# Expert routing of a two-layer kernel: statistics and gate rows taken from the attention stages, experts chosen batch by batch, the table loop in another order

## The diff under test

The layer-norm statistics of the first 24 tiles (`LAST`) are summed up on VectorE, and their roots taken on GpSimd, inside the attention stage; `route` does the last 8 tiles. Both gate matrices are fetched at the start of the first attention into `g.gw`. Experts are chosen for one batch (8 tiles) at a time: `choose(0)` to `choose(2)` stand between the tiles' normalisations, two tiles after their batch is complete, and `weigh` three tiles later; the logits use two PSUM banks in turn. The count of earlier tiles is a scan over the choices themselves, added in PSUM by a second matmul. In the table loop the two products of set i stand before `same_block(i + 1)`. Of the removed lines that stand in the kernel above, the whole-stage form of `choose` is left out here.

```diff
+    g.stat_tmp = mem.sb("stat_tmp", [P, 4, T])
+    g.stat_ve = mem.sb("stat_ve", [P, T])
+    g.gw = mem.sb("gate_rows", [P, 2, 2, E])
...
+def summarise(dve, g, run, t0, t1, twice):
+    seen = 7 * (run - 1)
+    tmp, ve = g.stat_tmp[:, :, t0:t1], g.stat_ve[:, t0:t1]
+    stats, steps = g.stats[:, t0:t1, :], g.stat_steps
...
+def roots(pool, g, run, t0, t1):
+    pool.wait_ge(g.stat_steps, 7 * run)
+    pool.tensor_tensor(g.rstd[:, t0:t1], g.stat_ve[:, t0:t1], g.neghalf[:, t0:t1], ALU.pow).then_inc(g.stat_roots, 1)
...
+            for i, gate in enumerate((a["routerT"], a["gate"])):
+                sp.dma_start(g.gw[:, i], gate.rearrange("(k p) e -> p k e", p=P)).then_inc(g.cleared, 16)
...
+            roots(pool, g, 2, 0, LAST)
...
+                if not more:
+                    dve.wait_ge(st_done, LAST)
+                    summarise(dve, g, 2, 0, LAST, False)
...
-            sp.dma_start(gw[:], gate.rearrange("(k p) e -> p k e", p=P)).then_inc(ld, 16)
...
-            pool.wait_ge(g.stat_steps, summed)
-            for t0, t1 in ((0, 4), (4, T)):
-                pool.tensor_tensor(g.rstd[:, t0:t1], stat_ve[:, t0:t1], g.neghalf[:, t0:t1], ALU.pow
-                                   ).then_inc(g.stat_roots, 1)
+            roots(pool, g, 3 + 2 * layer, LAST, T)
+            pool.memset(passed[:, 0, :], 0.0).then_inc(p_step, 1)
...
-            pe.wait_ge(ld, 16)
...
+                b, r = divmod(t, TB)
                 pe.wait_ge(ev, t + 1)
+                if b >= 2 and r == 0:
+                    pe.wait_ge(chosen, b - 1)
                 for k in range(2):
-                    last = pe.matmul(plg[:, t * E:(t + 1) * E], zTs[:, t % 2, k, :], gw[:, k, :],
+                    last = pe.matmul(plg[b % 2][:, r * E:(r + 1) * E], zTs[:, t % 2, k, :], gw[:, k, :],
                                      start=(k == 0), stop=(k == 1))
...
-            pe.wait_ge(v_step, CHOSEN)
-            sel = z[:, 1, :]
-            pe.matmul(prk[:, 0:T * E], upper[:], sel, start=True, stop=True)
-            pe.matmul(ptot[:, 0:T * E], g.ones[:], sel, start=True, stop=True).then_inc(rk_done, 1)
+            pe.wait_ge(p_step, 8)
+            pe.wait_ge(chosen, B)
+            pe.matmul(prk[:, 0:T * E], upper[:], lane_hot[0][:, 2:4, :].rearrange("p w n -> p (w n)"), start=True, stop=False)
+            pe.wait_ge(scanned, E)
+            pe.matmul(prk[:, 0:T * E], g.ones[:], passed[:, 0:T, :].rearrange("p t e -> p (t e)"), start=False, stop=True)
+            pe.matmul(ptot[:, 0:E], g.ones[:], passed[:, T, :], start=True, stop=True).then_inc(rk_done, 1)
...
+            def exponentials(b):
+                ts = slice(b * TB, (b + 1) * TB)
+                act.wait_ge(shifted, b + 1)
+                act.activation(ex[:, ts, :], l2[:, ts, :], ACT.Exp).then_inc(ex_done, 1)
+                act.activation(e1[:, ts], sm[:, ts], ACT.Exp).then_inc(ex_done, 1)
             for t in range(T):
                 copy_out(t)
                 token_high(t)
-            act.wait_ge(v_step, SHIFTED)
-            act.activation(ex, l2[:], ACT.Exp).then_inc(ex_done, 1)
-            act.activation(e1[:], sm[:], ACT.Exp).then_inc(ex_done, 1)
-            act.wait_ge(p_step, 7)
-            act.wait_ge(v_step, LANES)
+                if t >= TB and t % TB == AFTER + 2:
+                    exponentials(t // TB - 1)
+            exponentials(B - 1)
+            act.wait_ge(p_step, 8)
+            act.wait_ge(lanes_known, 1)
...
-            summarise(dve, g, stat_tmp, stat_ve, False)
-            dve.wait_ge(g.stat_roots, roots + 1)
+            n = [0]
+            def step(ins):
+                n[0] += 1
+                ins.then_inc(v_step, 1)
+                dve.wait_ge(v_step, n[0])
+            def choose(b):
+                ts = slice(b * TB, (b + 1) * TB)
+                dve.wait_ge(lg_done, (b + 1) * TB)
+                step(dve.tensor_copy(lg[:, ts, :].rearrange("p t e -> p (t e)"), plg[b % 2][:, 0:TB * E]))
+                for src, top, oh in ((lg, m0, oh0), (l2, m1, oh1)):
+                    step(dve.tensor_reduce(top[:, ts], src[:, ts, :], AX.X, ALU.max))
+                    step(dve.tensor_tensor(wk[:, ts, :], src[:, ts, :], over_e(top[:, ts], TB), ALU.is_equal))
+                    step(dve.tensor_tensor(wk2[:, ts, :], wk[:, ts, :], over_t(rev[:], TB), ALU.mult))
+                    step(dve.tensor_reduce(r0[:, ts], wk2[:, ts, :], AX.X, ALU.max))
+                    step(dve.tensor_tensor(oh[:, ts, :], over_t(rev[:], TB), over_e(r0[:, ts], TB), ALU.is_equal))
+                    if src is lg:
+                        step(dve.scalar_tensor_tensor(l2[:, ts, :], oh0[:, ts, :], MASKED, lg[:, ts, :],
+                                                      ALU.mult, ALU.add))
+                dve.tensor_tensor(wk[:, ts, :], oh0[:, ts, :], oh1[:, ts, :], ALU.add).then_inc(chosen, 1)
+                if b == B - 1:
+                    dve.wait_ge(chosen, B)
+                    for e in range(E):
+                        dve.tensor_tensor_scan(passed[:, 1:T + 1, e], g.ones[:, 0:T], wk[:, :, e], 0.0,
+                                               ALU.mult, ALU.add).then_inc(scanned, 1)
+                step(dve.tensor_tensor(l2[:, ts, :], lg[:, ts, :], over_e(m0[:, ts], TB), ALU.subtract))
+                dve.tensor_tensor(sm[:, ts], m1[:, ts], m0[:, ts], ALU.subtract).then_inc(shifted, 1)
+            def weigh(b):
+                ts = slice(b * TB, (b + 1) * TB)
+                dve.wait_ge(ex_done, 2 * b + 2)
+                step(dve.tensor_reduce(den[:, ts], ex[:, ts, :], AX.X, ALU.add))
+                step(dve.tensor_scalar(den[:, ts], den[:, ts], 1e-9, 1.0, ALU.mult, ALU.add))
+                step(dve.tensor_tensor(den[:, ts], den[:, ts], e1[:, ts], ALU.add))
+                step(dve.reciprocal(share[:, 0, ts], den[:, ts]))
+                step(dve.tensor_tensor(share[:, 1, ts], share[:, 0, ts], e1[:, ts], ALU.mult))
+            dve.wait_ge(g.stat_roots, 2 + 2 * layer)
             for t in range(R):
-                if t == 1:
-                    dve.wait_ge(g.stat_roots, roots + 2)
                 center(t)
             for t in range(T):
                 token_low(t)
                 if t + R < T:
                     dve.wait_ge(lo_done, t + 1)
+                    if t + R == LAST:
+                        dve.wait_ge(g.stat_roots, 3 + 2 * layer)
                     center(t + R)
...
+                if t == 1:
+                    summarise(dve, g, 3 + 2 * layer, LAST, T, False)
+                if t == 2:
+                    dve.wait_ge(p_step, 8)
+                if t >= TB and t % TB == AFTER:
+                    choose(t // TB - 1)
+                if t >= TB and t % TB == AFTER + 3:
+                    weigh(t // TB - 1)
+            choose(B - 1)
...
             dve.wait_ge(rk_done, 1)
-            dve.wait_ge(ex_done, 1)
-            step(dve.tensor_reduce(den[:], ex, AX.X, ALU.add))
-            tot = ptot[:, 0:T * E].rearrange("p (t e) -> p t e", e=E)
-            step(dve.tensor_copy(ex, tot))
-            step(dve.tensor_scalar(wk2, ex, 0.0, 1.0, ALU.mult, ALU.add))
-            for e in range(E):
-                last = dve.tensor_tensor_scan(l2[:, :, e], wk2[:, :, e], ex[:, :, e], 0.0, ALU.mult, ALU.add)
-                n[0] += 1
-                last.then_inc(v_step, 1)
-            dve.wait_ge(v_step, n[0])
-            step(dve.tensor_scalar(cnti[:], l2[:, T - 1, :], float(C * P - 1), None, ALU.add))
+            step(dve.tensor_scalar(cnti[:], ptot[:, 0:E], float(C * P - 1), None, ALU.add))
             step(dve.tensor_scalar(cntj[:], cnti[:], (C * P).bit_length() - 1, None, ALU.logical_shift_right))
             step(dve.tensor_copy(cnt[:], cntj[:]))
-            step(dve.tensor_tensor_scan(cumt[:], wk2[:, 0, :], cnt[:], 0.0, ALU.mult, ALU.add))
+            step(dve.tensor_tensor_scan(cumt[:], g.ones[:, 0:E], cnt[:], 0.0, ALU.mult, ALU.add))
             step(dve.tensor_tensor(base[:], cumt[:], cnt[:], ALU.subtract))
             step(dve.tensor_scalar(base[:], base[:], float(C * P), None, ALU.mult))
-            step(dve.tensor_tensor(l2[:], l2[:], ex, ALU.subtract))
-            step(dve.tensor_tensor(l2[:], l2[:], prk[:, 0:T * E].rearrange("p (t e) -> p t e", e=E), ALU.add))
-            step(dve.tensor_tensor(l2[:], l2[:], over_t(base[:]), ALU.add))
+            step(dve.tensor_tensor(lg[:], prk[:, 0:T * E].rearrange("p (t e) -> p t e", e=E), over_t(base[:]), ALU.add))
             for k, oh in enumerate((oh0, oh1)):
-                step(dve.tensor_tensor(wk2, oh[:], l2[:], ALU.mult))
+                step(dve.tensor_tensor(wk2, oh[:], lg[:], ALU.mult))
                 step(dve.tensor_reduce(slot[:, k, :], wk2, AX.X, ALU.add))
             step(dve.tensor_copy(sloti[:], slot[:]))
             step(dve.tensor_scalar(lanei[:], sloti[:], P - 1, None, ALU.bitwise_and))
-            step(dve.tensor_scalar(lane[:], lanei[:], -1.0, None, ALU.mult))
```

(93 more changed lines are left out.)

## What the kernel has to compute

```python
x = x + L0_attention(ctx, layernorm(x))          # latents attend to 77 context rows
x = x + L0_ffn(layernorm(x))                     # router -> 2 of 8 experts, relu, F = 1024
x = x + L1_attention(layernorm(x), ctx)          # 16 heads of 16
x = x + L1_ffn(layernorm(x))                     # gate -> 2 of 8 experts, silu * up, F = 512

# routing, the same in both layers:
logits = x_norm @ gate                           # (4096, 8)
probs = softmax(logits)
top_w, top_idx = top_k(probs, 2)
top_w = top_w / (sum(top_w) + 1e-09)
out = sum over the 2 chosen experts of top_w * expert(x_norm)
```

## The kernel as it stood

| | before |
| --- | --- |
| time, median of 3 runs | 1905.55 us |
| the profiled execution's own time | 1910.07 us |
| its span | 1908.4 us |
| TensorE busy (share of the span) | 1610.3 us (84%) |
| VectorE busy | 1101.4 us (58%) |
| ScalarE busy | 854.0 us (45%) |
| GpSimd busy | 712.3 us (37%) |
| mean granted TensorE clock | 0.909 |

### Profiler output for the unedited kernel

One profiled execution on the slowest core, in us unless ns is written; L12 is line 12 of the kernel. 1 busy time (PEld: TensorE's weight loads), 2 busy tenths in 40 slices (PEclk: granted clock), 3 DMA queues, 4 the chain that ended last, 5 costly groups with the idle time before them and its releaser, 6 DMA issues. The chain is left out here.

```text
span 1908.4 us, 38766 instructions
## 1 busy us (share of the span) xinstructions
PE 1610.3 (84%) x12456; PEld 1188.1 (62%) x12457; DVE 1101.4 (58%) x1819; ACT 854.0 (45%) x1506; POOL 712.3 (37%) x515
## 2 busy tenths in 40 slices
PE   4798898897987369999999994899968479999997
PEld 1433434334337358888888882677757468888886
DVE  4677677687676524445554431788857434444443
ACT  1663755655634215555554440466744312222221
POOL 2401302104001014655555441577760025556554
PEclk9899899899895679999999996799995689999999
DMA  4321320412307134555553221200016043333333
GB/s 127 105 67 45 110 66 25 129 44 77 100 22 271 59 141 128 141 140 135 132 132 66 47 42 37 83 24 22 24 56 221 0 133 59 62 56 58 63 55 45
DMA packets 104310, 159.84 MB, mean 84 GB/s; under 512 B 10810, under 2 KB 69998, under 8 KB 104110
## 3 DMA queue, kind: packets, MB, share of 16 engines
q1 hardware_dynamic: 73007, 117.52, 19.0%
q0 software_dynamic: 29952, 40.91, 12.3%
q10 hardware_dynamic: 1279, 0.46, 0.1%
HBM read 91.49 MB, written 67.37 MB: 83 GB/s over the span
## 5 line engine op out<-in xcount | busy, mean ns | idle before, releaser
L1234 PE MATMUL e_ph<-e_zTt,weights_a 128*128 128x256 f16 x3744 | 424.6, 274 | 32.5 <-issue 28.3
L1234 PEld LDWEIGHTS e_ph<-e_zTt,weights_a 128*128 x3744 | 360.6, 98 | 96.1 <-issue 53.1
L1188 POOL DMA_INDIRECT e_zt<-token_parts,slot_token x156 | 167.1, 1071 | 271.4 <-issue 263.4
L1319 ACT ACTIVATE e_h<-e_ph,e_b 128x256 f32<-128x256 f32 x312 | 131.0, 471 | 240.0 <-PE e_ph L1234 162.6
L1367 DVE TENSOR_TENSOR e_hl<-e_h,e_hh 128x512 f16<-128x512 f32 x156 | 104.7, 692 | 226.7 <-ACT e_hh L1333 202.1
L1198 POOL DMA_INDIRECT token_rows<-e_ysb,slot_token x78 | 151.7, 1945 | 200.1 <-DVE e_ysb L1384 185.7
L1248 PE MATMUL e_pyt<-weights_b,e_hh 128*128 x1248 | 210.7, 273 | 1.1 <-DVE e_ysb L1384 1.1
L640 ACT ACTIVATE probs<-lower_banks,shift 128x1024 f32<-128x1024 f32 x128 | 137.7, 1111 | 118.8 <-PE lower_banks L500 113.8
L1198 POOL DMA_INDIRECT out_dram<-e_ysb,slot_token x78 | 124.5, 1596 | 133.9 <-DVE e_ysb L1388 110.5
L1248 PE MATMUL e_pyt<-weights_b,e_hl 128*128 x624 | 170.1, 273 | 0.0
L1358 DVE SCALAR_TENSOR_TENSOR e_g<-e_ph,e_h 128x512 f32<-128x512 f32 x78 | 54.0, 692 | 178.1 <-PE e_ph L1234 171.3
(11 more groups left out here) (240 smaller groups left out, 2973.0 us busy)
## 6 DMA issues: line engine op xcount, KB each, us to landing
weight_parts<-w_split SPq DMA_DIRECT2D x32, 512.0 KB, 3.3
weights_a<-weight_parts SPq DMA_DIRECT2D x16, 1024.0 KB
x_sb<-in_u SPq DMA_DIRECT2D x24, 512.0 KB
weight_parts<-x_sb SPq DMA_DIRECT2D x24, 512.0 KB
w_raw<-in_w1T SPq DMA_DIRECT2D x16, 512.0 KB, 4.4
w_raw<-in_w2T SPq DMA_DIRECT2D x16, 512.0 KB, 4.7
weights_b<-weight_parts SPq DMA_DIRECT2D x8, 1024.0 KB
token_parts<-x_sb SPq DMA_DIRECT2D x8, 1024.0 KB, 5.3
```

The costliest lines, as they stand in the source:

```text
L1188: pool.indirect_dma_start(zt[:, i % 2, c, :], None, g.zrows, at).then_inc(ld[i % 2], 16)
L1234: last = pe.matmul(ph[:, q, f, :], up_w(wp, e, k, 2 * q + f), zTs[:, s, 2 * zp + k, :], start=(n == 0), stop=(n == 5))
L1319: last = act.activation(h32[:, q % 2, f, :], ph[:, q, f, :], ACT.Relu, bias=b1[:, bass.ds(e, 1), 2 * q + f], scale=1.0 / WS)
```

## A guess before measuring

The two route stages were taken to bound the kernel, TensorE waiting for a transfer, VectorE's chain and the table loop. Savings of 28 us per layer, 56 in all, less 3 us for attention, gave 1852 us; range 1832 to 1873.

## On the chip

The kernel now needs 3.2% less time.

The changed kernel takes 1845.22 us (median of four runs, 1844.98 to 1845.61) and the kernel before 1906.1 us (median of four runs, one more than in the table of before): a ratio of 0.9679, 95% interval 0.9663 to 0.9696, some 61 us less. The forecast was 1852 us with a range of 1832 to 1873 us.

A forecast was written before the change was run, and what follows sets the result against it.

The forecast's parts named there:

- the table term: Route stages' table loop: reordered, a set costs about 3.6 us in place of 6.9; 20 us saved per layer.
- Choosing: Route stages, copy of the logits to the known lane: 15.7 us becomes 9.5, 6 us saved.
- Start and tiles: Route stages' start and tiles: tiles flow about 6 us earlier with gate rows and roots ready; early choices charged 4 us.
- Attention: Attention stages: sums and roots of 24 tiles cost GpSimd about 4 us near the end; 3 us charged in all.
- the two table terms: Table loop in route: its 48 us stretch becomes about 29, and its first set starts 2 us earlier.
- The way to a slower kernel: Route stages: early choices starve TensorE, clock stays low; GpSimd's roots stall layer 1's attention; about 1912 us, slower chance 0.02.

## Afterwards

### Why the prediction was right

The main cause of the 61 us is the order of VectorE's work in the table loop. With the order alone changed, the kernel took 1853.4 us against 1907.65 us, 54 us less; with all of the change except the order it took 1900.83 us, 7 us less. Before, VectorE first waited for TensorE to finish a set, then built the next set's rows and only then the products that TensorE was standing for. With the products first, VectorE builds while TensorE multiplies.

- **The direction and the place were right.** The forecast named the table loop as the largest term and read it from TensorE's idle times of 2.43 and 3.56 us before each set. The loop went from 48.03 to 24.37 us in layer 1 and from 49.44 to 24.71 in layer 0.
- **The size of the table term was the step most off.** The forecast set 20 us a layer: about 3.6 us a set, near the 3.7 to 4.0 us that TensorE's matmuls of a set took, so that 48 us become 29, and 2 us for an earlier first set (its own terms add up to 21). Measured: 23.7 us in layer 1's loop (24.37 / 8 = 3.05 us a set) and 1.7 us ahead of it, 25.4 us. TensorE's idle time in the loop fell from 18.0 to 4.0 us, and its busy time from 30.04 to 20.39 us, since the mean granted clock rose from 0.74 to 0.92 and a set's matmuls fell from about 4.0 to 2.36 us. The forecast had the first part and left out the second. With the order alone changed the clock rose too (to 0.90), so it is a consequence of the order. The profile of before had a sign of it: the last two sets, which follow one another without idle time, took 6.15 us together, 3.87 and 2.28.
- **Choosing: 6 us a layer forecast, 5.5 measured** from the copy of the last logits to the end of the choosing, where each slot's place in its block is known (15.67 to 10.16 us). With all experts chosen behind the last tile this stretch took 12.76 us, so 2.6 us of the 5.5 come from choosing early and 2.9 are left for the rest of the change there, the shorter counting above all; no run had the counting alone.
- **Start and tiles: 6 us gained and 4 lost forecast, a net of 2; measured 0.8 in layer 1.** The gate rows and the roots were ready: with all experts chosen behind the last tile, the stretch up to the copy of the last logits fell from 45.03 to 39.49 us, 5.5 less, and early choosing took 4.8 us of that back. TensorE waited four times in the tiles: 1.24 us behind VectorE's wait for constants from GpSimd, which the forecast did not see, and 1.30, 1.18 and 1.19 us behind the three early choices. With the constants' wait and ScalarE's exponentials moved later the kernel took 1842.03 us, not told apart from the changed one, and waits of 0.68, 1.37 and 1.37 us for VectorE stayed: this bears out the reason given, too little idle time on VectorE.
- **So early choosing by itself earned nothing that could be measured.** With all experts chosen behind the last tile the kernel took 1843.35 us (ratio 0.9661, interval 0.9645 to 0.9678) against 1845.22 us (0.9679, 0.9663 to 0.9696): the tiles were 4.8 us shorter and the choosing 2.6 us longer.
- **Attention: 3 us forecast for both layers, 3 to 6 measured in layer 1 alone.** The tail of layer 1's attention, where the early sums and roots of the layer norm's statistics stood in the way of VectorE and GpSimd, grew from 25.3 to 28.4 us in the changed kernel's trace, and to between 28.3 and 31.6 us in three more traces with the same attention code. In layer 0 no price is to be seen: its route stage began at 572.3 to 574.4 us in five traces with early sums and at 572.7 and 573.5 us in two without. With the early sums undone on layer 1 the tail was 25.3 us again and the route stage 6.5 us longer; the kernel took 1847.27 us, not told apart from the changed one.
- **The sum.** Twice (0.8 + 5.5 + 25.4) less 3.1 is 60.3 us, against 60.9 measured (1906.1 - 1845.22). The forecast's own 53 us is short by 10.8 us in the two table terms, and has 3.4 us too much in the start, the tiles and the choosing. That the sum comes within 1 us of the measured time is in part luck, as the attention stage of one and the same code differs by more than that between traces.
- **The way to a slower kernel did not come.** In the choosing the clock stayed at 0.50, as before, and early choices did starve TensorE, but for 3.7 us in layer 1, and the table loop's clock rose.

What stays open: in the traces the two route stages account for 51.4 us of the order's 54. The other 3 us lie in stages whose code is the same, and the four executions of the kernel with the order alone changed are 6.7 us apart (1850.34 to 1857.05). The gate rows and layer 0's early sums were not taken out by themselves.

### What to carry to other kernels

In a double-buffered loop between two engines, put the instruction that the other engine is waiting for ahead of the one that waits for the other engine; here that exchange of two blocks was worth 54 us of 1907.65. When idle time between bursts of matmuls shrinks, price the matmuls at the clock that the trace shows in dense stretches as well as at the one they have now: 2.36 and 4.0 us for a set here, and the last set of the kernel before, with no idle time ahead of it, had taken 2.28. Work that is moved into another engine's gaps has to be weighed against those gaps: three early choices of 3.6 us and weighings of 1.1 us, put into idle time of 0.30 us a tile, gave back on the tiles (4.8 us) at least what they saved at the end (2.6 us, and 0.4 up to the table's first matmul).

### What the runs showed of the hardware

- A narrow VectorE step can last as long as the GpSimd operation beside it: sums of 24 columns took 2.12 us each in layer 1's attention, ending within 0.04 us of a GpSimd product of 2.61 and 2.27 us, while the same steps of 24 columns took 0.18 us each in layer 0's attention, where GpSimd was idle. The Trainium skill, "Trainium Architecture — The Big Picture", section "What this means for kernel authors", calls the port pair of the two engines "an exclusive lock (not a bandwidth split)"; these two steps agree. Not all of VectorE's steps were held: three TENSOR_TENSORs of 24 columns took 0.20 us each beside the first of the two GpSimd operations, which then took 2.61 us where the next took 2.27.
- The order of another engine's instructions changed TensorE's granted clock: 128 matmul records of the table took 30.04 us busy at a mean clock of 0.74, and 20.76 us at 0.90 with nothing but VectorE's order changed. Behind an idle time of 2.43 us the clock fell to 0.50 within a set; with idle times of at most 1.29 us it stood at 1.00 through six sets.
- Unchanged code differs between traces: the same attention stage of layer 1 took 224.1 us from its first score matmul to its last addition in the kernel before and 219.7 us in the kernel with the loop's order alone changed; with the early sums in it, it took 227.8, 227.8, 230.3 and 230.9 us in four traces.
